# The FFN stage as one straight program, with combine weights spread by DMA, a kept transposed input and routing in batches

## The chip, the cores and the metric

The kernel runs on 1 core of a Trainium2 chip. The metric is the device time of one execution in microseconds (us). Three runs before the change took 1814.95, 1820.63 and 1825.86 us; the median is 1820.63 us. One more execution was recorded by the hardware profiler, and all rows below come from it. TensorE is written PE (PEld is its weight load), VectorE DVE, ScalarE ACT, GpSimd POOL, and SyncE, which issues the DMAs, SP.

## The reference

The input `x` has the shape (8, 1024, 128): 8192 tokens of 128 numbers. Two sublayers are applied in turn:

```
x = x + layernorm(attention(layernorm(x)))
x = x + layernorm(ffn(layernorm(x)))
```

`attention` is a gated linear attention with 8 heads of width 64, and it is not changed in its arithmetic. `ffn` is a mixture of experts. For each token h = layernorm(x):

```
logits  = h @ gate_w.T                      # 8 experts
scores  = softmax(logits)
topk_w, topk_i = top_k(scores, 2)
topk_w  = topk_w / (sum(topk_w) + 1e-20) * 2.5
combine = zeros(T, 8) with topk_w at topk_i
g = silu(h @ w_gate[e]) * (h @ w_up[e])     # each expert e, F = 176
y = sum over e of combine[:, e] * (g[e] @ w_down[e])
y = y + (silu(h @ sw_gate) * (h @ sw_up)) @ sw_down   # shared experts, width 352
```

All is float32 and must stay near float32 in precision.

## The kernel before

The 8192 tokens are cut into 16 groups of 512 (`NG = 16`, `GT = 512`). A first program does the attention of all groups with hand-written order (`PLAN`); in its last steps for each group it norms the group for the FFN (`XH2`), transposes it into `XT2` and takes the 8 logits of each token into `LG`. It ends about 1175 us into the span. The FFN stage follows; the change is in it.

**Tiles.** The 8 x 176 expert columns are laid end to end (1408 = 11 tiles of 128, `FT = 11`) and followed by the 352 shared columns (tiles of 128, 128 and 96), so a group has `NF = 14` units f = 0 to 13. A unit computes 128 hidden columns for 512 tokens.

**Precision.** A float32 factor is split into a high part, rounded to the one-pass type fp32r, and a remainder. `split3` makes a product out of three one-pass matmuls: remainder x high, high x remainder, high x high. GUH/GUL are the parts of the gate and up weights, XH/XL those of the transposed input, WDH/WDL those of the down weights, HGH/HGL those of the hidden values.

**A unit, `hidden(f)`, `unit(f)`, `down(f)`.** PE makes G (3 matmuls) and U (3). For the expert tiles one more matmul makes C: SEL (16 rows of 0 and 1) times CT (the combine weights transposed, high part and remainder in 16 rows) puts into PSUM the combine weight that each hidden row has for each token. ACT takes SG = silu(G). DVE multiplies TU = SG x U and then HG = TU x C (for the shared tiles only HG = SG x U). ACT copies HG to HGH, POOL subtracts to HGL, and PE adds the unit to Y with 3 matmuls, `LAG = 3` units later. The last two tiles of a group (`f >= SPLIT = 12`) are not split: HG is used as plain float32.

```
            nc.vector.tensor_tensor(TU[:, f % 2, :], SG[:, f % 2, :], U[f % 2][:, :], ALU.mult).then_inc(s.tu_done, 1)
            v.wait_ge(s.tu_done, f + 1)
            nc.vector.tensor_tensor(HG[:, f % (LAG + 1), :], TU[:, f % 2, :], C[f % 2][:, :], ALU.mult).then_inc(s.hg_done, 1)
```

**A group** is one block (`moe_block`): engines start it together, the last downs are drained at its end, and blocks 1 to 14 run in a hardware loop of two. During a group DVE also prepares the next one: layer norm statistics of X again, MXHAT, 24 small routing instructions (`route`, five parts after units 7 to 11), and XL; PE transposes MXHAT and the routing (CHT) into the two C banks; ACT takes XH and CT from them. And it finishes the group before: ACT copies Y to YS, PE turns it back, DVE norms it into OSUM, POOL adds it to X, SP stores it. G, U, C and Y take two PSUM banks each, all eight.

**Before group 0** a block exponentiates all logits, splits the gate and up weights (from GUR, loaded at the start of the kernel), norms and routes group 0, and loads and splits the down weights and SEL. DVE and POOL instructions are queued in the order written; a wait holds all that is behind it on that engine.

Of the kernel before, what the change touches and what calls it, by code (L numbers as in the profile page):

```python
# [13 lines left out]
P = 128  # L14
NT = 4
# [10 lines left out]
SPLIT = NF - 2  # L26
# [54 lines left out]
class AttentionSems:  # L81

    def __init__(self, sem):
# [35 lines left out]
        self.zeroed = sem("zeroed")  # L119


class MoeSems:


    def __init__(self, sem):
        self.link = sem("link")
        self.var_ready = sem("var_ready")
        self.rstd_ready = sem("rstd_ready")
        self.exp_in = sem("exp_in")
        self.exp_done = sem("exp_done")  # L130
        self.routed = sem("routed")
        self.xhat_ready = sem("xhat_ready")
        self.xt_done = sem("xt_done")
        self.ct_done = sem("ct_done")
        self.xh_ready = sem("xh_ready")
        self.g_done = sem("g_done")
        self.silu_done = sem("silu_done")
        self.u_done = sem("u_done")
        self.tu_done = sem("tu_done")
        self.y_out = sem("y_out")  # L140
        self.y_turned = sem("y_turned")
        self.hgh_done = sem("hgh_done")
        self.hgl_done = sem("hgl_done")
        self.hg_done = sem("hg_done")
        self.down_done = sem("down_done")
        self.normed = sem("normed")
        self.x_final = sem("x_final")
        self.wo_done = sem("wo_done")
        self.wo_read = sem("wo_read")
        self.xh2_ready = sem("xh2_ready")  # L150
        self.xt2_done = sem("xt2_done")
        self.xt2_ready = sem("xt2_ready")
        self.logits_done = sem("logits_done")
        self.logits_ready = sem("logits_ready")
        self.all = [self.link, self.var_ready, self.rstd_ready, self.exp_in, self.exp_done, self.routed,
                    self.xhat_ready, self.xt_done, self.ct_done, self.xh_ready, self.g_done, self.silu_done,
                    self.u_done, self.y_out, self.y_turned, self.hgh_done, self.hgl_done,
                    self.tu_done, self.hg_done, self.down_done, self.normed, self.x_final, self.wo_done,
                    self.wo_read, self.xh2_ready, self.xt2_done, self.xt2_ready, self.logits_done, self.logits_ready]
# [14 lines left out]
class Norms:  # L174

    def __init__(self, nc, s, st, mv, ve, rs, half):
        self.nc, self.s, self.st, self.mv, self.ve, self.rs, self.half = nc, s, st, mv, ve, rs, half

    def statistics(self, link, lane, src):

        nc, s = self.nc, self.s
        for t in range(NT):
            last = nc.vector.bn_stats(self.st[:, lane, t, :], src(t))
        link(last)
        for t in range(NT):
            last = nc.vector.bn_aggr(self.mv[:, lane, t, :], self.st[:, lane, t, :])
        link(last)
        nc.vector.tensor_scalar(self.ve[:, lane, :], self.mv[:, lane, :, 1], LN_EPS, None, ALU.add).then_inc(s.var_ready, 1)  # L190

    def roots(self, pool, counted, lanes):

        pool.wait_ge(self.s.var_ready, counted)
        n, lanes = len(lanes) * NT, slice(lanes[0], lanes[-1] + 1)
        self.nc.gpsimd.tensor_tensor(self.rs[:, lanes, :].rearrange("p l t -> p (l t)"), self.ve[:, lanes, :].rearrange("p l t -> p (l t)"),
                                     self.half[:, 0:n], ALU.pow).then_inc(self.s.rstd_ready, 1)

    def apply(self, v, lane, n, src, dst, tiles=range(NT)):

        v.wait_ge(self.s.rstd_ready, n)
        for t in tiles:
            last = self.nc.vector.tensor_scalar(dst(t), src(t), self.mv[:, lane, t, 0:1], self.rs[:, lane, t:t + 1], ALU.subtract, ALU.mult)  # L203
        return last

    def __call__(self, v, link, n, src, dst, lane=0):

        self.statistics(link, lane, src)
        return self.apply(v, lane, n, src, dst)


def build(nc, x, Wq, Wk, Wv, Wa, ba, Wo, gamma, beta, gate_w, w_gate, w_up, w_down, sw_gate, sw_up, sw_down,
          c_ident, c_masks, c_same, c_sel, c_rank, y):
# [3 lines left out]
    with top:  # L217
# [6 lines left out]
        def clear(engine, used):  # L224
            for s in used.all:
                engine.sem_clear(s)

# [6 lines left out]
        RANK = sbuf(top, "RANK", [P, E])  # L234

        load_first, load_rest, load_ffn, stored = sem("load_first"), sem("load_rest"), sem("load_ffn"), sem("stored")
        load_w, load_c, load_sel = sem("load_w"), sem("load_c"), sem("load_sel")

        def group_tile(g, t):
            if isinstance(g, int):  # L240
                return X[:, g * NT + t, :]
            return X[:, bass.ds(g * NT + t, 1), :].rearrange("p o d -> p (o d)")

        def group_of(tensor, g):
            return tensor[:, bass.ds(g * NT, NT), :] if not isinstance(g, int) else tensor[:, g * NT:(g + 1) * NT, :]

        def split3(out, wh, wl, xh, xl):
# [3 lines left out]
            return nc.tensor.matmul(out, wh, xh, start=False, stop=True)  # L251

# [504 lines left out]
        with moe:  # L757
# [15 lines left out]
            def norms(s):  # L773
                return Norms(nc, s, ST, MV, VE, RS, HALF)

# [384 lines left out]
```

## Time and profile before

| what | value |
|---|---|
| median of three runs | 1820.63 us (1814.95 to 1825.86) |
| the profiled execution's own time | 1818.18 us |
| its span, first to last instruction | 1816.4 us (1.8 us of the time lie outside it) |
| PE, PEld busy over the span | 1537.1 us (85%), 1166.9 us (64%) |
| DVE, ACT, POOL busy | 1208.0 us (67%), 694.9 us (38%), 706.5 us (39%) |
| mean granted PE clock | 0.919 of full speed |
| DMA over the span | 17.44 MB, mean 10 GB/s |

A row of the timeline is: start in us, length in us, engine, line, operation, output <- inputs, shapes, count, and in brackets the idle time before it with what ended it. A row of one line's view is: line, engine, operation, count, then the shortest, the median and the longest duration in ns, and the first and the last start. A row of groups has, after the first bar, busy us and mean ns of one, and after the second the idle time before them. A row of windows has the busy us of PE, PEld, DVE, ACT and POOL, each with its count, then the granted clock, the DMA share and GB/s. A matmul's end is modelled: matmuls overlap, so their cost is read from the distance of their starts. A DVE or POOL duration includes time in which the started instruction was held.

### The profile page before, as it was taken

How to read it: one execution, taken by the hardware profiler on the slowest of the kernel's cores; microseconds unless marked ns; L12 is line 12 of the kernel's file. 1: busy time of each engine (PE TensorE's matmuls, PEld its weight loads, DVE VectorE, ACT ScalarE, POOL GpSimd, SP SyncE). 2: the span in 40 equal slices, each digit the busy share in tenths (PEclk: the TensorE clock that was granted, in tenths of full speed). 3: DMA queues.
4: the chain of work that ended last, by engine and by line, in shares of the span. 5: the costliest groups of instructions: out<-in, count | busy, mean ns of one | idle time of the engine just before them, and what ended most of it. 6: DMA issues, size and time to landing. Idle time of an engine off the chain costs nothing. (4 is left out here: it accounts for less than half of the span.)

```text
span 1816.4 us, 77013 instructions
## 1 busy us (share of the span) xinstructions
PE 1537.1 (85%) x34768; PEld 1166.9 (64%) x34768; DVE 1208.0 (67%) x2710; ACT 694.9 (38%) x1145; POOL 706.5 (39%) x506
## 2 busy tenths in 40 slices
PE   4778878887877887878888777579999999999998
PEld 3566666666766766766666666556666666666665
DVE  1556666566666566556655665477888887888875
ACT  3414424324334234144243342334444444444443
POOL 4413423333243244134332431144455444454444
PEclk9788988889999989988888898689999999999999
DMA  6000000000000000000000000000000000000000
GB/s 172 4 4 4 4 5 4 4 4 4 5 4 4 4 4 3 4 3 4 4 4 4 4 4 4 23 1 7 6 6 12 6 6 6 6 6 12 6 6 12
DMA packets 18947, 17.44 MB, mean 10 GB/s; under 512 B 2672, under 2 KB 16080, under 8 KB 18656
## 3 DMA queue, kind: packets, MB, share of 16 engines
q1 hardware_dynamic: 18656, 12.92, 2.5%
q8 instruction: 261, 4.28, 1.0%
q14 instruction: 30, 0.25, 0.0%
HBM read 8.72 MB, written 4.19 MB: 7 GB/s over the span
## 5 line engine op out<-in xcount | busy, mean ns | idle before, releaser
L1018 POOL TENSOR_TENSOR HGL<-HG,HGH 128x512 fp32r<-128x512 f32 x192 | 248.8, 1299 | 298.6 <-ACT HGH L1003 298.0
L436 PE MATMUL L<-KQ 64*32 64x16 f32 x23552 | 285.2, 195 | 90.9 <-issue 87.6
L436 PEld LDWEIGHTS L<-KQ 64*32 64x32 f32 x23552 | 253.7, 112 | 167.3 <-issue 156.4
L716 DVE TENSOR_TENSOR KQ<-KQ,TT 128x1024 f32<-128x1024 f32 x192 | 266.3, 1387 | 65.6 <-PE L L436 64.3
L519 POOL TENSOR_TENSOR RS<-VE,HALF 128x4 f32<-128x4 f32 (+1 forms) x48 | 60.6, 1262 | 535.9 <-DVE VE L615 324.9
L701 DVE COPY_PREDICATED DIAG<-MASK,L 128x256 f32<-128x256 uint32 x160 | 88.6, 554 | 202.2 <-PE L L436 199.0
L998 ACT ACTIVATE SG<-G 128x512 f32<-128x512 f32 x224 | 134.0, 598 | 191.5 <-PE G L251 190.0
L1044 DVE TENSOR_TENSOR TU<-SG,U 128x512 f32<-128x512 f32 x176 | 120.3, 683 | 86.5 <-PE C L958 81.7
L1003 ACT ACTIVATE HGH<-HG 128x512 fp32r<-128x512 f32 x192 | 120.7, 629 | 86.7 <-DVE HG L1046 84.5
L249 PE MATMUL PJ<-XH,WL 128*128 128x512 f32 x192 | 93.5, 487 | 37.5 <-ACT Q L465 30.6
L1046 DVE TENSOR_TENSOR HG<-TU,C 128x512 f32<-128x512 f32 x176 | 120.9, 687 | 6.1
L519 POOL TENSOR_TENSOR RN<-N,HALF 128x32 f32<-128x32 f32 x16 | 86.8, 5428 | 89.4 <-DVE N L629 89.4
L461 ACT ACTIVATE AL<-PJ,BA 128x512 f32<-128x512 f32 x64 | 44.0, 688 | 200.4 <-PE PJ L251 200.1
L249 PE MATMUL G<-MXH,GUL 128*128 128x512 f32 x224 | 95.3, 425 | 10.3 <-PEq L936 7.7
L497 ACT ACTIVATE OT<-OB 128x512 f32<-128x512 f32 x64 | 38.3, 598 | 166.5 <-PE OB L401 165.9
L469 ACT ACTIVATE KSQ<-PJ 128x512 f32<-128x512 f32 x64 | 38.2, 597 | 161.4 <-PE PJ L251 161.4
L560 POOL TENSOR_TENSOR KQ<-Q,AL 128x1024 f32<-128x1024 f32 x32 | 90.6, 2851 | 0.0
L970 PE MATMUL Y<-HGH,WDL 128*128 128x512 f32 x192 | 90.5, 471 | 0.0
L251 PE MATMUL U<-MXH,GUH 128*128 128x512 f32 x224 | 89.2, 398 | 0.0
L251 PE MATMUL G<-MXH,GUH 128*128 128x512 f32 x224 | 88.9, 397 | 0.0
L250 PE MATMUL G<-MXL,GUH 128*128 128x512 f32 x224 | 88.4, 395 | 0.0
L249 PE MATMUL U<-MXH,GUL 128*128 128x512 f32 x224 | 88.4, 394 | 0.0
(136 smaller groups left out, 3291.2 us busy)
## 6 DMA issues: line engine op xcount, KB each, us to landing
out<-X SPq DMA_DIRECT2D x16, 256.0 KB, 2.3
GUR<-in_L_ffn_w_gate SPq DMA_DIRECT2D x1, 704.0 KB, 17.7
GUR<-in_L_ffn_w_up SPq DMA_DIRECT2D x1, 704.0 KB, 5.6
WD<-in_L_ffn_w_down SPq DMA_DIRECT2D x1, 704.0 KB, 4.8
MASK<-const_masks SPq DMA_DIRECT2D x1, 320.0 KB, 4.1
X<-in_L_attn_x SPq DMA_DIRECT2D x1, 256.0 KB, 2.8
OT<-in_L_attn_Wq SPq DMA_DIRECT2D x1, 256.0 KB, 3.0
OT<-in_L_attn_Wk SPq DMA_DIRECT2D x1, 256.0 KB, 3.8
```

What stands on the lines that cost most here:

```text
L249: nc.tensor.matmul(out, wl, xh, start=True, stop=False)
L251: return nc.tensor.matmul(out, wh, xh, start=False, stop=True)
L436: last = nc.tensor.matmul(L[b:b + wide, 2 * c + h, n * many:(n + 1) * many], k, q, start=True, stop=True)
L519: nc.gpsimd.tensor_tensor(out, base, HALF[:, 0:n], ALU.pow).then_inc(made, 1)
L560: nc.gpsimd.tensor_tensor(KQ[:, g % 2, 0, pairs_of(c), :], Q0[:, pairs_of(c), :], AL[:, pairs_of(c), :], ALU.mult).then_inc(s.qa, 1)
L716: nc.vector.tensor_tensor(kq, kq, gates, ALU.mult).then_inc(s.upd, 1)
L970: nc.tensor.matmul(out, WDL[:, f, :], HGH[:, f % (LAG + 1), :], start=(f == 0), stop=False)
L998: nc.scalar.activation(SG[0:rows, f % 2, :], G[f % 2][0:rows, :], ACT.Silu).then_inc(s.silu_done, 1)
L1003: nc.scalar.activation(HGH[:, (f - 1) % (LAG + 1), :], HG[:, (f - 1) % (LAG + 1), :], ACT.Copy).then_inc(s.hgh_done, 1)
L1018: nc.gpsimd.tensor_tensor(HGL[:, f % (LAG + 1), :], HG[:, f % (LAG + 1), :], HGH[:, f % (LAG + 1), :].bitcast(F32), ALU.subtract).then_inc ...
L1044: nc.vector.tensor_tensor(TU[:, f % 2, :], SG[:, f % 2, :], U[f % 2][:, :], ALU.mult).then_inc(s.tu_done, 1)
L1046: nc.vector.tensor_tensor(HG[:, f % (LAG + 1), :], TU[:, f % 2, :], C[f % 2][:, :], ALU.mult).then_inc(s.hg_done, 1)
```

## The change

The attention program also stores each group's XT2 to a DRAM tensor `xt_kept` (SP, and ACT's next write of XT2 waits for the store), exponentiates the logits of the first four groups and routes them in its last phases. The FFN stage becomes one block without a loop, its semaphores count through all 224 units (16 groups x 14), and a group's last downs run under the next group's first units. The input of a group comes back from `xt_kept` by DMA (two buffers XTR): no second layer norm, no MXHAT, no transposes of it; ACT makes XH and POOL XL. Routing is done for four groups (16 token tiles) at a time: batch 0 in the attention program, batches 1 to 3 on DVE in groups 1, 5 and 9, after units 8 to 12. The matmul C, SEL and the split of CT are gone: ACT takes CT (8 rows, float32), SP stores it to `ct_kept`, waits for it, and then loads each expert's row into all hidden rows of that expert, CB[:, f, :] (128 x 512 float32 for each of 11 tiles: 18 DMAs and 2816 KB a group), one group ahead, as soon as unit f of the group before has used CB. HG = TU x CB. All 14 units are split in three. The turned output has a bank of its own (YT), as the turned weights (CP).

```diff
+                    for g in range(NG):
+                        sp.wait_ge(s.evac, EVAC["x", g, 0])
+                        sp.dma_start(xt_kept[g, :, :], XT2[:, :]).then_inc(xt_stored, 16)
...
+                            if ph == NG and step == 0:
+                                first_centred()
+                            if ph == NG and 4 <= step < 4 + PARTS:
...
+                                route(v, link, KSQ[:, 0, :].rearrange("p (i t e) -> p i t e", i=4, e=E),
+                                      KSQ[:, 1, 0:4 * RT].rearrange("p (i t) -> p i t", i=4), step - 4, 0)
...
+                    def spread_weights(g, f):
+                        if g:
+                            sp.wait_ge(m.weighted, weighted(g - 1, f))
+                        for e, r, end in pieces(f):
+                            row = ct_kept[g, e:e + 1, :]
+                            row = bass.AP(tensor=row.tensor, offset=row.offset, ap=[[0, end - r], [1, GT]])
+                            sp.dma_start(CB[r:end, f, :], row).then_inc(load_cb[f], 16)
+
+                    def keep_weights(g):
+                        sp.wait_ge(m.ct_out, g + 1)
+                        sp.dma_start(ct_kept[g, :, :], CT[:, g % 2, :]).then_inc(m.ct_stored, 16)
+                        sp.wait_ge(m.ct_stored, 16 * (g + 1))
...
+                    for g in range(NG):
+                        if g + 2 < NG:
+                            load_input(g + 2)
+                        if g + 1 < NG:
+                            keep_weights(g + 1)
+                        for f in range(FT):
+                            if g + 1 < NG:
+                                spread_weights(g + 1, f)
+                            if f == 8 and g:
+                                store(g - 1)
...
-                            if f < FT:
-                                if f >= 2:
-                                    pe.wait_ge(s.hg_done, f - 1)
-
-                                last = nc.tensor.matmul(C[f % 2][:, :], SEL[:, f, :], CT[:, hf, :], start=True, stop=True)
...
-                            if f >= SPLIT:
-                                pe.wait_ge(s.hg_done, f + 1)
-                                nc.tensor.matmul(out, WD[0:rows, f, :], HG[0:rows, f % (LAG + 1), :], start=False, stop=(f == NF - 1)).then_inc(s.down_done, 1)
-                                return
...
+                    for j, (g, f) in enumerate(STEPS):
+                        hidden(j)
+                        if j >= LAG:
+                            down(j - LAG)
+                        if f == 4 and g:
+                            turn_output(g - 1)
+                        if f == 9 and g + 2 < NG:
+                            turn_weights(g + 2)
...
+                    act.wait_ge(load_ffn, 5 * 16)
+                    nc.scalar.activation(GUH[:, :, 0:cut], GUR[:, :, 0:cut], ACT.Copy).then_inc(m.guh, 1)
+                    take_weights(0)
+                    take_input(0)
...
+                        if f == 3 and g:
+                            take_output(g - 1)
+                        if f == 6 and g + 1 < NG:
+                            take_input(g + 1)
+                        if f == 11 and g + 2 < NG:
+                            take_weights(g + 2)
...
+                    for j, (g, f) in enumerate(STEPS):
+                        low(j)
+                        if f == 6:
+                            if g:
+                                roots(g - 1)
+                            if g + 1 < NG:
+                                input_remainder(g + 1)
+                        if f == 8 and g:
+                            add_normed(g - 1)
...
+                        nc.vector.tensor_tensor(TU[:, j % 2, :], SG[:, j % 2, :], U[j % 2][:, :], ALU.mult).then_inc(m.tu_done, 1)
+                        if j > LAG:
+                            v.wait_ge(m.hgl_done, j - LAG)
+                        v.wait_ge(load_cb[f], 16 * (g + 1) * len(list(pieces(f))))
+                        v.wait_ge(m.tu_done, j + 1)
+                        nc.vector.tensor_tensor(HG[:, j % (LAG + 1), :], TU[:, j % 2, :], CB[:, f, :], ALU.mult).then_inc(m.weighted, 1)
...
+                    for j, (g, f) in enumerate(STEPS):
+                        unit(j)
+                        if g:
+                            if f == 5:
+                                statistics(g - 1)
+                            elif f == 7:
+                                apply(g - 1)
+                        if g % 4 == 1 and f >= 8 and f - 8 < PARTS and (g + 3) // 4 < NG // 4:
...
+                            route(v, link, W8[:, :, :, :], R1[:, :, :], f - 8, batch)
```

## Rows read from the trace of the kernel before

**Rows 1.** Busy time by windows, a steady stretch of the FFN stage.
```profile
1240.00:1320.00 80.00, 78.92 (x306) 52.44 (x306) 67.19 (x163) 35.84 (x60) 38.10 (x29) 1.00 0.02 7
```
**Rows 2.** Waits between 1240 and 1720 us: total us, times, longest.
```profile
POOL HGL L1018 <- ACT HGH L1003: 231.9, 112, 9.1
...
PE G L249 <- PEq L936: 6.3, 12, 0.8
```
**Rows 3.** Timeline, PE: units with C, then units of the shared tiles.
```profile
1402.33 0.50 PE L970 MATMUL Y<-HGH,WDL 128*128 128x512 f32 x1
...
1405.04 0.50 PE L970 MATMUL Y<-HGH,WDL 128*128 128x512 f32 x1
...
1413.98 0.39 PE L249 MATMUL G<-MXH,GUL 128*128 128x512 f32 x1
...
1416.07 0.40 PE L249 MATMUL G<-MXH,GUL 128*128 128x512 f32 x1
```
**Rows 4.** Timeline, PE: transposes, the unsplit downs, the next block's first matmul.
```profile
1418.13 0.60 PE L850 MATMUL C<-ident,MXHAT 128*128 128x128 f32 x4
1418.49 0.48 PE L249 MATMUL G<-MXH,GUL 128*96 128x512 f32 x1
...
1421.78 1.88 PE L967 MATMUL Y<-HG,WD 128*128 128x512 f32 x4
1423.99 0.47 PE L249 MATMUL G<-MXH,GUL 128*128 128x512 f32 x1 [0.32 <-PEq L936]
```
**Rows 5.** The unsplit downs: the line's own view, and the last group's in the timeline.
```profile
L967 PE MATMUL Y<-HG,WD x64: 590/590/593, 1229.6 to 1806.7; 128*128 128x512 f32 x32, 96*128 96x512 f32 x32
...
1805.38 1.88 PE L967 MATMUL Y<-HG,WD 128*128 128x512 f32 x4
```
**Rows 6.** Groups of instructions from 1130 us on, ACT's two of a unit.
```profile
L998 ACT ACTIVATE SG<-G 128x512 f32<-128x512 f32 x224 | 134.0, 598 | 191.5 <-PE G L251 190.0
...
L1003 ACT ACTIVATE HGH<-HG 128x512 fp32r<-128x512 f32 x192 | 120.7, 629 | 86.7 <-DVE HG L1046 84.5
```
**Rows 7.** Views of single lines: POOL's and DVE's large element-wise instructions.
```profile
L716 DVE TENSOR_TENSOR KQ<-KQ,TT x192: 1207/1220/3352, 49.1 to 1138.9; 128x1024 f32<-128x1024 f32 x192
...
L1018 POOL TENSOR_TENSOR HGL<-HG,HGH x192: 1277/1295/1383, 1198.2 to 1802.6; 128x512 fp32r<-128x512 f32 x192
...
L1046 DVE TENSOR_TENSOR HG<-TU,C x176: 686/686/690, 1196.8 to 1798.6; 128x512 f32<-128x512 f32 x176
```
**Rows 8.** Timeline of the attention program, one meeting of POOL and DVE.
```profile
1133.03 2.18 POOL L544 TENSOR_TENSOR X<-X,OSUM 128x512 f32<-128x512 f32 x1 [3.57 <-DVE OSUM L604]
...
1134.49 1.80 DVE L716 TENSOR_TENSOR KQ<-KQ,TT 128x1024 f32<-128x1024 f32 x1 [0.40 <-PE L L436]
```
**Rows 9.** Norm of the output: timeline on DVE, and POOL's root line.
```profile
1429.52 0.89 DVE L185 BATCH_NORM_STATS2 MST<-Y 128x6 f32<-128x128 f32 x4
...
1430.85 1.05 DVE L190 TENSOR_SCALAR MVE<-MMV 128x4 f32<-128x4 f32 x1
...
1439.35 1.36 DVE L203 TENSOR_SCALAR OSUM<-Y,MMV,MRS 128x128 f32<-128x128 f32 x4
...
L196 POOL TENSOR_TENSOR MRS<-MVE,HALF x18: 998/1647/1648, 1178.0 to 1810.5; 128x8 f32<-128x8 f32 x14, 128x4 f32<-128x4 f32 x4
```
**Rows 10.** A routing line's own view.
```profile
L782 DVE TENSOR_TENSOR W<-W,R x96: 191/192/1283, 1184.5 to 1764.0; 128x32 f32<-128x32 f32 x96
```
**Rows 11.** DMA issues of the page: count, KB each, median us to landing.
```profile
out<-X SPq DMA_DIRECT2D x16, 256.0 KB, 2.3
...
WD<-in_L_ffn_w_down SPq DMA_DIRECT2D x1, 704.0 KB, 4.8
```
**Rows 12.** Start of the FFN stage: two timeline rows, and POOL's group WDL.
```profile
1175.09 0.34 SPq L877 DMA_DIRECT2D SELR<-const_sel  x1
...
1192.48 0.76 PE L249 MATMUL G<-MXH,GUL 128*128 128x512 f32 x1 [2.59 <-PEq L872]
...
L1013 POOL TENSOR_TENSOR WDL<-WD,WDH 128x1536 fp32r<-128x1536 f32 x1 | 3.4, 3448 | 9.6 <-POOLq L872 9.6
```

More of the change, by code:

```diff
@@ L171, in __call__ @@
         self.engine.wait_ge(self.sem, self.n)
[L174 to L209, printed above, removed]
 def build(nc, x, Wq, Wk, Wv, Wa, ba, Wo, gamma, beta, gate_w, w_gate, w_up, w_down, sw_gate, sw_up, sw_down,
-          c_ident, c_masks, c_same, c_sel, c_rank, y):
+          c_ident, c_masks, c_same, c_rank, xt_kept, ct_kept, y):
     x_g = x.rearrange("b (u t p) d -> p (b u) t d", t=NT, p=P)
@@ new lines, in down @@
+                    def down(j):
+                        g, f = STEPS[j]
+                        rows = FTILES[f][1]
+                        if j == 0:
+                            pe.wait_ge(m.wdl, 2)
+                        if f == 0 and g >= 2:
+                            pe.wait_ge(m.y_out, g - 1)
+                        pe.wait_ge(m.hgl_done, j + 1)
+                        out, high, low = Y[g % 2][:, :], HGH[0:rows, j % (LAG + 1), :], HGL[0:rows, j % (LAG + 1), :]
+                        nc.tensor.matmul(out, WDL[0:rows, f, :], high, start=(f == 0), stop=False)
+                        nc.tensor.matmul(out, WDH[0:rows, f, :], low, start=False, stop=False)
+                        nc.tensor.matmul(out, WDH[0:rows, f, :], high, start=False, stop=(f == NF - 1)).then_inc(m.down_done, 1)
@@ new lines, in statistics @@
+                    def statistics(g):
+                        v.wait_ge(m.y_turned, g + 1)
+                        for t in range(NT):
+                            last = nc.vector.bn_stats(ST[:, t, :], YT[:, t * P:(t + 1) * P])
+                        link(last)
+                        for t in range(NT):
+                            last = nc.vector.bn_aggr(MV[:, t, :], ST[:, t, :])
+                        link(last)
+                        nc.vector.tensor_scalar(VE[:, :], MV[:, :, 1], LN_EPS, None, ALU.add).then_inc(m.var, 1)
@@ L1156 @@
     out = nc.dram_tensor("out_0", (B, SEQ, D), F32, kind="ExternalOutput").ap()
-    build(nc, *args, out)
+    kept = [nc.dram_tensor(name, shape, F32, kind="Internal").ap() for name, shape in (("xt_kept", (NG, P, GT)), ("ct_kept", (NG, E, GT)))]
+    build(nc, *args, *kept, out)
     r = _run(nc, [arrays], core_ids=[0])
```

557 lines of the change are left out of this document (250 added, 307 removed).

## The prediction

> **What bounds the kernel now.** I read the windows first. In a steady stretch of the FFN stage PE is busy 78.92 of 80 us at full clock, DVE 67.2, ACT 35.8 and POOL 38.1 [rows 1]. The waits say the same from the other side: POOL waits for ACT 231.9 us in 480 us, and PE's only own wait of note is the block boundary, 0.5 us each [rows 2]. So PE's stream sets the time of a group, and every matmul slot taken out counts until another engine is late. The period: the first unsplit down starts at 1229.6 us in group 0 and at 1805.38 in group 15, so a group takes (1805.38 - 1229.6) / 15 = 38.39 us [rows 5].
>
> **PE, part by part.** The distance of equal matmuls of two successive units is 2.71 us with C and 2.09 without [rows 3]. Both have 9 other matmuls, so one slot is 2.09 / 9 = 0.232 us, and C costs 0.62 us, more than two slots. Removing 11 of them saves 6.8 us a group. The unsplit downs hold PE from 1421.78 to 1423.99, 2.21 us with the 0.32 us of the block boundary [rows 4]; six split matmuls take 6 x 0.232 = 1.39, which saves 0.8. Four transposes take 0.36 us until the next matmul starts [rows 4] and disturb the slot after; of three sets two stay: 0.4 saved. The hardware loop and its boundary go with this. PE's stream for a group becomes 38.4 - 6.8 - 0.8 - 0.4 = 30.4; built from below it is 14 x 2.09 + 2 x 0.44 = 30.1. I take 30.2.
>
> **What must keep up with 30.2.** ACT: 14 x (0.60 + 0.63) + three copies of about 0.6 = 19 us [rows 6]. POOL: 14 HGL, XL and the add at 1.295 each [rows 7] plus a root of 1.0 (the shortest of its line, the 4-column form) [rows 9] = 21.7. DVE: 11 x 2 x 0.686 + 3 x 0.686 + 2.4 for statistics (1429.52 to 1431.90) + 1.4 for the norm [rows 9] = 21.0; X's statistics, MXHAT and XL leave it. None is over 30.2 by itself.
>
> **The new contact.** HG used to read C from PSUM, and its 176 durations lie between 686 and 690 ns although POOL is at HGL half of the time [rows 7]. Now both its inputs, TU and CB, are in SBUF. The attention program has that form: L716 multiplies two SBUF tensors, and takes 1.22 us at the median but up to 3.35 [rows 7]. The meeting shown says why: POOL's add, of the same size as HGL, takes 2.18 us instead of 1.3, and the L716 that starts inside it at 1134.49 takes 1.80, ending 1.08 after POOL's end at 1135.21 [rows 8]. One of them is held while the other reads; about 0.14 us of start-up overlaps. So HG and POOL now exclude each other. Per unit that is 0.69 + 1.30 = 1.98 us at most and some 1.7 at least, against PE's 2.09: it fits, with nothing to spare. Per group it is 21.7 + 11 x 0.69 = 29.3 at most, against 30.2.
>
> The Trainium skill (SBUF — State Buffer, "Who interferes with whom") says that a DVE instruction with two SBUF inputs contends with a GpSimd instruction that reads SBUF and that the loser blocks until the other is over; by this rule alone each HG could wait a whole HGL, the lockstep rival below. The trace agrees on the blocking, with the 3.35 us against 1.22.
>
> **Where it does not fit.** I follow a unit from the start of its G, with the durations above and hops of 0.03 to 0.08. U is ready at 1.6, TU runs to 2.3, HG to 3.0, HGH waits for SG of the next unit and ends at 4.2, HGL at 5.5; the down wants it at 3 x 2.09 + 1.39 = 7.6. Slack 2.1. But HGL of the unit before runs just when HG wants to start; HG then ends at 4.1, and the following units end HGL between 5.6 and 6.6: about 1 us of slack is left, and PE still isn't stopped. In units 5 to 9 come the extras: statistics (2.4 on DVE, whose last instruction was already held to 1.05 by POOL [rows 9]), a root and XL on POOL after unit 6 (2.3), the norm on DVE after 7 (1.4), the add on POOL after 8 (1.3): 7.4 us on a cycle with 0.1 to 0.4 us to give per unit. Walked through in order, HGL of unit 6 comes 0.3 us after PE wants it, unit 7 behind root and XL a further 1.4, unit 8 behind the norm 1.0, unit 9 behind the add 0.9. So PE, and all units queued behind that down, lose 3.6 us. Bounds: nothing, if these run side by side; 5.4 us, if only the 2 us of slack come off the 7.4. Units 11 to 13 need no CB, and the slack returns. 15 groups x 3.6 = 54 us.
>
> **Routing.** One batch has 21 DVE instructions with 4 times the columns; 0.19 us for 32 columns [rows 10] gives about 0.30 for 128, 6.3 us. 13 have two SBUF inputs, and one was held to 1.28 [rows 10]; with six POOL instructions in those five units I add 6 x 1.0. DVE then needs 6.3 + 6 + 5.6 for its units = 17.9 us where PE takes 10.4 + 0.4 and has 2 of the stall above: 5 too much, less 1 of slack. 3 batches x 4 = 12 us (0 to 24). Batch 0 lies beside the attention's last phases, where DVE mostly waits; I cost it at nothing, about 7 us if that cover is gone. The `xt_kept` stores cost nothing either: ACT's copy of the next XT2, and the ACT copies queued behind it, now wait for a store, but a 256 KB one lands in 2.3 us [rows 11] and has a whole group of the attention for it.
>
> **DMA and SP.** 2816 KB a group. `w_down`'s 704 KB land in 4.8 us [rows 11]; at that rate 4 x 4.8 = 19 us, under 30.2 and a group ahead. 21 DMA issues at about 0.34 [rows 12] are 7 us on SP, which has nothing else; SP's own wait for the stored weights holds only loads of the next group. HG's new wait for its load would hold all of DVE's later units, and with them the banks of U; with a group of lead I cost it at nothing. Bounds: the queue overlaps everything (nothing), or each of the 18 loads waits out its own 2.3 us [rows 11], 41 us a group.
>
> **Start and end.** The FFN stage's first issue is at 1175.09 and its first G at 1192.48 [rows 12]. Now G needs only GUH's first columns, the kept input (about 3 us), XH 0.6 and XL 1.3: about 1180. Then PE stops before unit 2 for GUL: `w_down` is issued third, lands near 1182, DVE casts it (about 1, an estimate), then two GUL remainders of 1504 columns (1.7 to 2.0 each by 0.686 for 512) and WDL on POOL (3.45 [rows 12]) exclude each other: 1189.9. With some 2 us at the low clock (the first G took 0.76 there, 0.47 in the steady part [rows 4, 12]) and 2.8 of matmuls already done, that is a steady start at 1189.1; before, 1807.26 - 16 x 38.39 = 1193.0. 4 us gained. At the end the last HGL chain adds 1.0, and the add moves from DVE (0.69) to POOL (1.3): 0.6; the 9.1 us behind PE's end (1807.26 to the span's 1816.4 [rows 5]) stay.
>
> **The sum.** 1189.1 + 16 x 30.2 + 54 + 12 + 10.7 = 1749.0 of span, against 1816.4: -67.4. The profiled execution's time was 1818.2, 2.4 below the median of 1820.6; against the median it is 1753.
>
> **Rivals.** (1) PE alone decides: HG and POOL settle into gaps and the extras hide. For it: each engine's sum is under 30.2. Against: 29.3 of exclusive time with clumps. Without the 54 and the 12: span 1683, time about 1687 to 1710. Chance 0.2. (2) Lockstep: every HG waits for the HGL before it, and the loop HG 0.55, HGH 0.63, HGL 1.30 and 0.11 of hops makes 2.59 us a unit: 11 x 2.59 + 3 x 2.09 + 0.9 = 35.7 a group, 1189.1 + 571 + 12 + 10.7 = 1783, time 1787. Against: after HG the next HG is asked for 0.64 us later, HGL 0.74 later, so HG should win. Chance 0.1. (3) Slower: the spreading DMAs become the bound. All rows of one load read the same 2 KB of DRAM; no row shows such a load. It decides from 38.5 us a group, 75 GB/s, on; if the loads run one after another, 41 us or more, 1189 + 16 x 41.4 + 22 = 1873. Against: 704 KB landed in 4.8 us, which one load after another in 2 KB rows could hardly do. Chance 0.12 with 0.03 for ending near no change. The Trainium skill (DMA: Bandwidth & Descriptors, "Latency and other measured facts") gives 103 GB/s for copies whose rows alias in HBM; by it 2816 KB would take an estimated 28 us, just hidden, and no run here shows it yet.
>
> **How the numbers follow.** The forecast (stalls of 2 to 5 us a group, 1715 to 1785) has 0.55. I predict 1753. The range reaches down to rival 1's point, 1687, and up past rival 2, to 1800; it leaves out rival 3 and a little on either side. This kernel's times differ by 0.3% each way, so 0.5% (9 us) is about what tells a change: faster 0.85, within 0.03, slower 0.12.
>
> **What would show it.** Distance of successive G starts 2.09 in units 0 to 4, and longer in 6 to 9; HG's durations spread from 0.69 up to 2, with POOL's; PE waiting for HGL in units 6 to 9 and for DVE during batches; a group period near 33.8; first G near 1180 with a gap before unit 2. HG waiting for a DMA would be rival 3, a period of 30.2 rival 1, a distance of 2.6 in all units rival 2. A lower granted clock than 1.0 in the steady stretch would be a cost that I left out.

## The result and the profile after

| | before | after |
|---|---|---|
| median time (both on one chip, 4 runs each) | 1821.5 us | 1745.7 us |
| lowest to highest | 1814.95 to 1825.86 | 1741.97 to 1749.44 |
| profiled execution: time, span | 1818.2, 1816.4 | 1744.0, 1742.2 |
| FFN stage: first SP issue to the span's end | 641.3 | 570.1 |
| a group, plain / with a routing batch | 38.4 / 38.4 | 33.3 / 38.3 |

The ratio is 0.9587, with a 95% interval of 0.955 to 0.9624: 76 us faster, 7 us below the 1753 that was predicted. The times of the stage and of a group are the ones to compare: the attention program ahead of the FFN stage, whose arithmetic did not change, ended 3 us earlier in the execution after (1172.1 against 1175.1), and up to 33 us later than that in runs below that have the same attention program.

The page's engine sums, and the largest of the combine weights' loads in its list of DMA issues:

```profile
PE 1439.4 (83%) x34560; PEld 1151.0 (66%) x34560; DVE 1108.2 (64%) x2190; ACT 698.0 (40%) x1178; POOL 805.3 (46%) x553
...
CB<-ct_kept SPq DMA_DIRECT2D x64, 256.0 KB, 3.3
```
The windows of two stretches of the FFN stage (length, then busy time of PE, weight loads, DVE, ACT and POOL, granted clock, DMA share, GB/s):

```profile
1240.00:1320.00 80.00, 70.19 (x299) 52.54 (x298) 60.20 (x102) 39.75 (x71) 56.66 (x40) 1.00 0.32 101
1400.00:1480.00 80.00, 75.45 (x330) 58.09 (x329) 55.58 (x97) 42.01 (x75) 58.83 (x42) 1.00 0.35 107
```
Against [rows 1], PE has lost its full row: 70 to 75 of 80 us, still at full clock. DVE is down by 7 to 12 us, POOL up by some 20. No engine is full any more, so what sets the end is the order of work, and that is seen in the waits. The waits from 1240 to 1690 us (total, times, longest):

```profile
PEld Y L907 <- POOL HGL L1002: 29.3, 37, 1.1
PEld U L197 <- DVE TU L1054: 28.6, 19, 3.1
DVE OSUM L1041 <- POOL MRS L990: 28.1, 13, 2.2
PE U L197 <- DVE TU L1054: 20.4, 19, 2.7
```
Before, PE waited for little beside its block boundary [rows 2]. Now it waits for POOL's HGL and DVE's TU, and DVE waits for POOL's root. One plain group shows where. PE's timeline, each row the first matmul of a unit's gate, up or down (unit 7 begins at 1439.18); the bracket is the idle time and who ended it:

```profile
1439.18 0.39 PE L197 MATMUL G<-MXH,GUL 128*128 128x512 f32 x1
...
1441.27 0.39 PE L197 MATMUL G<-MXH,GUL 128*128 128x512 f32 x1
...
1443.36 0.39 PE L197 MATMUL G<-MXH,GUL 128*128 128x512 f32 x1
...
1445.06 0.50 PE L907 MATMUL Y<-HGH,WDL 128*128 128x512 f32 x1 [0.15 <-POOL HGL L1002]
...
1446.22 0.48 PE L197 MATMUL G<-MXH,GUL 128*128 128x512 f32 x1
...
1448.04 0.50 PE L197 MATMUL U<-MXH,GUL 128*128 128x512 f32 x1 [0.87 <-DVE TU L1054]
...
1449.53 0.40 PE L197 MATMUL G<-MXH,GUL 128*128 128x512 f32 x1
...
1451.64 0.50 PE L907 MATMUL Y<-HGH,WDL 128*128 128x512 f32 x1 [0.57 <-POOL HGL L1002]
...
1454.59 0.50 PE L907 MATMUL Y<-HGH,WDL 128*128 128x512 f32 x1 [0.59 <-POOL HGL L1002]
...
1457.47 0.39 PE L197 MATMUL G<-MXH,GUL 128*128 128x512 f32 x1
```
Units 7 and 8 take 2.09 us each, as the prediction had it. Units 9 to 12 take 2.86 (with the transposes in it), 3.31, 2.91 and 2.95, and then it is 2.08 again. The four stops come to 2.2 us; the slot after each is longer too (0.33 instead of 0.23). What DVE and POOL did in the same time:

```profile
1440.20 0.82 DVE L1034 TENSOR_SCALAR MVE<-MMV 128x4 f32<-128x4 f32 x1
...
1446.02 1.36 DVE L1041 TENSOR_SCALAR OSUM<-YT,MMV,MRS 128x128 f32<-128x128 f32 x4 [2.16 <-POOL MRS L990]
```
```profile
1443.18 1.83 POOL L1002 TENSOR_TENSOR HGL<-HG,HGH 128x512 fp32r<-128x512 f32 x1 [2.18 <-ACT HGH L954]
1444.97 1.01 POOL L990 TENSOR_TENSOR MRS<-MVE,HALF 128x4 f32<-128x4 f32 x1
1445.96 1.28 POOL L986 TENSOR_TENSOR MXL<-XTR,MXH 128x512 fp32r<-128x512 f32 x1
1447.21 1.27 POOL L1002 TENSOR_TENSOR HGL<-HG,HGH 128x512 fp32r<-128x512 f32 x1
```
The root's input is ready at 1441.0. The root stands behind the HGL of unit 6 in POOL's queue; POOL sits idle for 2.18 us until that HGL's input comes, runs it, and does the root only at 1444.97. That input is late because DVE has the statistics (1438.88 to 1441.02) ahead of unit 6's TU and HG. DVE, which has the norm next in its own queue, stands still for 2.16 us until then; TU of the following unit comes late, and so does everything behind it.

The views of single lines (shortest, median and longest duration in ns) show the contact on SBUF:

```profile
L1002 POOL TENSOR_TENSOR HGL<-HG,HGH x224: 1267/1294/1847, 1189.2 to 1730.0; 128x512 fp32r<-128x512 f32 x112
L1059 DVE TENSOR_TENSOR HG<-TU,CB x176: 691/694/3444, 1185.1 to 1722.7; 128x512 f32<-128x512 f32 x176
L1052 DVE TENSOR_TENSOR HG<-SG,U x48: 671/684/690, 1209.8 to 1728.3; 128x512 f32<-128x512 f32 x32, 96x512 f32<-96x512 f32 x16
```
HG with both inputs in SBUF takes up to 3.44 us at the start of the stage, beside POOL's WDL, and up to 2.23 in the steady part; 80 of the 176 take over 0.75 us. The shared-expert form of HG (L1052), with U in PSUM, never leaves 671 to 690 ns, and HG with C in PSUM did not either [rows 7]. A second SBUF input is not the only way into the contact: MVE, a TENSOR_SCALAR with one input in SBUF, takes 0.81 us or more in every group and 0.17 at the end, when POOL is idle.

The turned output's transposes start once a group, so their distance is the period. In PE's timeline, two plain groups with a routing group between them:

```profile
1329.68 0.60 PE L880 MATMUL YT<-ident,YS 128*128 128x128 f32 x4
...
1362.96 0.60 PE L880 MATMUL YT<-ident,YS 128*128 128x128 f32 x4
...
1401.29 0.60 PE L880 MATMUL YT<-ident,YS 128*128 128x128 f32 x4
...
1434.58 0.60 PE L880 MATMUL YT<-ident,YS 128*128 128x128 f32 x4
```
33.28, 38.33 and 33.29 us. "Period" below is this distance, and "stage" the time from SP's first issue of the FFN stage to the end of the span.

### The profile page after: what moved, and what is told of

Read it like the earlier page. It is cut to its first block and busy times, and to the rows that moved or that the text cites. A ratio compares the mean times of both kernels' runs of the same rounds, so it can differ in the third digit from the quotient of the medians.

```text
span 1742.2 us, 76040 instructions
## 1 busy us (share of the span) xinstructions
PE 1439.4 (83%) x34560; PEld 1151.0 (66%) x34560; DVE 1108.2 (64%) x2190; ACT 698.0 (40%) x1178; POOL 805.3 (46%) x553
## 5 line engine op out<-in xcount | busy, mean ns | idle before, releaser
L1002 POOL TENSOR_TENSOR HGL<-HG,HGH 128x512 fp32r<-128x512 f32 x224 | 329.3, 1482 | 154.6 <-ACT HGH L954 141.7
L712 DVE TENSOR_TENSOR KQ<-KQ,TT 128x1024 f32<-128x1024 f32 x192 | 279.3, 1456 | 65.6 <-PE L L427 63.1
L954 ACT ACTIVATE HGH<-HG 128x512 fp32r<-128x512 f32 x224 | 141.3, 631 | 165.5 <-DVE HG L1059 149.9
L1059 DVE TENSOR_TENSOR HG<-TU,CB 128x512 f32<-128x512 f32 x176 | 172.2, 978 | 24.4 <-DVE TU L1054 1.5
L1054 DVE TENSOR_TENSOR TU<-SG,U 128x512 f32<-128x512 f32 x176 | 119.9, 681 | 42.3 <-PE U L199 38.7
L197 PE MATMUL PJ<-XH,WL 128*128 128x512 f32 x192 | 93.3, 486 | 37.8 <-ACT Q L456 30.7
L197 PE MATMUL U<-MXH,GUL 128*128 128x512 f32 x224 | 93.7, 418 | 27.2 <-DVE TU L1054 23.1
L490 ACT ACTIVATE OT<-OB 128x512 f32<-128x512 f32 x64 | 38.3, 599 | 167.8 <-PE OB L392 167.2
L460 ACT ACTIVATE KSQ<-PJ 128x512 f32<-128x512 f32 x64 | 38.3, 598 | 162.1 <-PE PJ L199 162.1
L556 POOL TENSOR_TENSOR KQ<-Q,AL 128x1024 f32<-128x1024 f32 x32 | 89.5, 2816 | 0.6 <-ACT Q L456 0.6
L198 PE MATMUL U<-MXL,GUH 128*128 128x512 f32 x224 | 89.5, 399 | 0.0
```

The source lines that it names most:

```text
L197: nc.tensor.matmul(out, wl, xh, start=True, stop=False)
L198: nc.tensor.matmul(out, wh, xl, start=False, stop=False)
L712: nc.vector.tensor_tensor(kq, kq, gates, ALU.mult).then_inc(s.upd, 1)
L954: nc.scalar.activation(HGH[0:rows, j % (LAG + 1), :], HG[0:rows, j % (LAG + 1), :], ACT.Copy).then_inc(m.hgh_done, 1)
L1002: nc.gpsimd.tensor_tensor(HGL[0:rows, j % (LAG + 1), :], HG[0:rows, j % (LAG + 1), :], HGH[0:rows, j % (LAG + 1), :].bitcast(F32), ALU.sub ...
L1054: nc.vector.tensor_tensor(TU[:, j % 2, :], SG[:, j % 2, :], U[j % 2][:, :], ALU.mult).then_inc(m.tu_done, 1)
```

## The experiments

Twelve kernels ran. The table gives their periods; a ratio is against the kernel before on the same chip. Stage lengths are of the profiled execution.

| kernel | period, plain | with routing | stage | ratio (95%) |
|---|---|---|---|---|
| before | 38.2, 38.7 in turn | same | 641.3 | 1 |
| after | 33.28 | 38.3 | 570.1 | 0.9587 (0.955 to 0.9624) |
| e2: TU in PSUM | 31.4 | 36.6 | 540.4 | 0.9473 (0.9426 to 0.9519) |
| e3: POOL's extras spread | 30.5 to 30.7 | 35.3 to 35.6 | 530.2 | 0.9377 (0.9334 to 0.9419) |
| e4: routing over two groups | 33.3 | 35.6 and 35.6, or 36.0 and 35.6 | 568.7 | 0.958 (0.9527 to 0.9633) |
| e5: weights spread once | 33.3 | 38.3 | 569.0 | 0.9601 (0.9564 to 0.9638) |
| e6: e2, e3, e4 and the start | 30.12 | 33.4 and 31.7 | 515.9 | 0.9284 (0.9238 to 0.9329) |
| e10: e6, routing at idle units | 30.12 | 32.46 and 30.5 | 509.8 | 0.927 (0.9226 to 0.9313) |
| e9: e10 without e2 | 30.1 to 30.7 | 33.0 to 33.4 and 31.7 | 522.3 | 0.9327 (0.9287 to 0.9367) |
| e1: before, C in two units | 37.6, 38.1 | same | 623.2 | 0.9901 (0.9869 to 0.9933) |
| e8: e1 without routing | 35.1, 35.5 | none | 589.7 | one run |
| e8b: before without routing | 38.2, 38.7 | none | 647.7 | one run |
| e11: e10 and 16-row matmuls | 36.88 | 36.88 | 611.9 | one run |
| e12: e10 and 128-row matmuls | 32.61 | 32.61 | 540.6 | one run |

A stage holds its start as well, in which PE runs at half clock for a time that differs: from 1200 to 1210 us the granted clock was 0.52 in e8b and 1.00 before, so e8b's longer stage says nothing of the routing. The periods are the safer measure.

**What the stall is made of: e2 and e3.** e2 takes HG's contact with POOL away: TU goes into U's own PSUM bank, so that HG reads one operand from there.

```diff
-nc.vector.tensor_tensor(TU[:, j % 2, :], SG[:, j % 2, :], U[j % 2][:, :], ALU.mult).then_inc(m.tu_done, 1)
+nc.vector.tensor_tensor(U[j % 2][:, :], SG[:, j % 2, :], U[j % 2][:, :], ALU.mult).then_inc(m.tu_done, 1)
...
-nc.vector.tensor_tensor(HG[:, j % (LAG + 1), :], TU[:, j % 2, :], CB[:, f, :], ALU.mult).then_inc(m.weighted, 1)
+nc.vector.tensor_tensor(HG[:, j % (LAG + 1), :], U[j % 2][:, :], CB[:, f, :], ALU.mult).then_inc(m.weighted, 1)
```
U's next matmul then waits for HG of two units earlier instead of TU, so the bank is held longer.

> The changed kernel with TU written back into U's PSUM bank instead of SBUF, so that HG reads one PSUM and one SBUF operand; PE's next use of that bank waits for HG instead of TU. All is computed. Theory port: HG and HGL exclude each other only because both inputs of HG lie in SBUF; then all HG durations return to 0.69 us, no HGL is stretched to 1.83, and the 3.1 us a group that PE loses fall to 1 or less: period 33.3 to about 31, 1746 - 15 x 2.3 = about 1710. Rival queue order: PE loses these 3.1 us because the root, XL, the norm and the add are queued in front of HGL and HG in units 5 to 8, whatever the port does; then the period stays near 33 and the time within 10 us of 1746. Rival bank: U's bank is held 0.7 us longer, and PE waits for it instead: 1746 or slower.

e3 leaves the contact and changes POOL's queue alone: the root stands ahead of unit 6's HGL, and XL and the add come after units 9 and 11.

```diff
-                        low(j)
-                        if f == 6:
-                            if g:
-                                roots(g - 1)
-                            if g + 1 < NG:
-                                input_remainder(g + 1)
-                        if f == 8 and g:
-                            add_normed(g - 1)
+                        if f == 6 and g:
+                            roots(g - 1)
+                        low(j)
+                        if f == 9 and g + 1 < NG:
+                            input_remainder(g + 1)
+                        if f == 11 and g:
+                            add_normed(g - 1)
```

> The changed kernel with POOL's extra work moved: the root ahead of HGL of unit 6 (where POOL only waits), XL from behind unit 6 to behind unit 9, the add from behind unit 8 to behind unit 11. All is computed, and HG still reads CB and TU from SBUF. Theory queue order: the clump in units 6 to 8 is gone, DVE doesn't wait 2.2 us for the root in front of the norm, and the period falls from 33.3 to 31 or less: about 1746 - 15 x 2.3 = 1712. Theory port: the sum of exclusive time a group (29 us) and the meetings of HG and HGL stay, so at most the 2.2 us of the wait in part: period 32 to 33, 1725 to 1746.

Measured: e2 takes 1.9 us off the period, e3 2.7, and both together (e6) 3.16. PE still waits 19.6 us for HG at U's bank in e2 (1240 to 1690 us; 20.4 for TU in the kernel after), so the longer hold may be a part of what e2 leaves. The line views of e2:

```profile
L1005 POOL TENSOR_TENSOR HGL<-HG,HGH x224: 1262/1291/1352, 1190.0 to 1701.3; 128x512 fp32r<-128x512 f32 x112
L1062 DVE TENSOR_TENSOR HG<-U,CB x176: 690/692/694, 1186.7 to 1694.8; 128x512 f32<-128x512 f32 x176
```
and of e3:

```profile
L1002 POOL TENSOR_TENSOR HGL<-HG,HGH x224: 1268/1297/1852, 1195.4 to 1695.8; 128x512 fp32r<-128x512 f32 x112
L1058 DVE TENSOR_TENSOR HG<-TU,CB x176: 691/820/3436, 1191.2 to 1689.0; 128x512 f32<-128x512 f32 x176
```
In e2 the held instructions are gone on both sides; in e3 they are as long as before, and yet e3 gains more. So the contact is real and only part of the stall; the rest is the queue. In e2 the norm still waits for the root (the waits, 1240 to 1690 us):

```profile
DVE OSUM L1044 <- POOL MRS L993: 22.7, 14, 1.6
```
and in e3's waits of the same stretch that line no longer appears. The two overlap, since 1.9 + 2.7 is more than 3.16: a late HG matters where the cycle has no slack, and either remedy gives slack back. e3 moved the root, XL and the add together; no run has one of them alone.

**What C cost, and what it hid: e11, e12, e1, e8, e8b.** e11 puts C's price back alone into the fastest kernel (e10, below): a single-pass matmul with 16 rows of weights and 512 columns into each expert unit's G bank, ahead of the gate's matmuls. e12 has the same with 128 rows.

```diff
+                        if f < FT:
+                            nc.tensor.matmul(G[j % 2][:, :], GUH[0:16, 0, cols], XH[0:16, g % 2, :], start=True, stop=True)
                         split3(G[j % 2][0:rows, :], GUH[:, 0, cols]
```

> The two-group routing version with one matmul more in each expert unit, with 16 rows of weights and 512 columns, into G's bank ahead of G's own first matmul, which overwrites it; all is still computed. It puts back C's place in PE's stream without C's other effects. Theory: a 16-row matmul among 128-row ones costs 0.62 us, 11 x 0.62 = 6.8 us a group: period 30.1 to 36.9. Rival: it costs its slot, 0.232: 2.6 us a group, 32.7.

> As the run above, with 128 rows of weights in the added matmul. Theory: a full-height matmul costs one slot, 11 x 0.232 = 2.6 us a group: period 32.7. If it, too, costs 0.62 (36.9), the number of rows is not what made C dear.

The narrow matmul costs (36.88 - 30.12) / 11 = 0.615 us and the full one (32.61 - 30.12) / 11 = 0.226. C's cost of 0.62, read off [rows 3], holds, and it is the small height of its weights that made it dear. PE's timeline of e11, the narrow one in its neighbours:

```profile
1402.74 0.39 PE L914 MATMUL Y<-HGH,WDH 128*128 128x512 f32 x1
1403.06 0.49 PE L894 MATMUL G<-MXH,GUH 16*128 16x512 f32 x1
1403.48 0.50 PE L197 MATMUL G<-MXH,GUL 128*128 128x512 f32 x1
1403.82 0.39 PE L198 MATMUL G<-MXL,GUH 128*128 128x512 f32 x1
1404.05 0.40 PE L199 MATMUL G<-MXH,GUH 128*128 128x512 f32 x1
```
and of e12:

```profile
1403.12 0.40 PE L914 MATMUL Y<-HGH,WDH 96*128 96x512 f32 x1
1403.35 0.39 PE L894 MATMUL G<-MXH,GUH 128*128 128x512 f32 x1
1403.58 0.40 PE L197 MATMUL G<-MXH,GUL 128*128 128x512 f32 x1
```
The steps around the narrow one are 0.32, 0.42 and 0.34 where the full one has 0.23: the steps into and out of it are longer, and the one after as well.

e1 does the opposite in the kernel before: C's matmul stays in two units of eleven, and the other nine multiply by what lies in the C banks, so their combine weights are left out.

```diff
-                            if f < FT:
-                                if f >= 2:
-                                    pe.wait_ge(s.hg_done, f - 1)
+                            if f < 2:
```

> The kernel before, with the matmul C made only in units 0 and 1 of a group; units 2 to 10 multiply by what lies in the C banks, so their combine weights are left out. Nothing else is changed: no DMA, no new order, no CB. Theory PE stream: each C costs the 0.62 us read between unit distances (2.71 against 2.09), 9 of them 5.6 us a group, 16 groups 89 us: 1821 - 89 = 1732, and the group period falls from 38.4 to 32.8. Rival one slot: C costs only its own slot of 0.232 us, 2.1 us a group, 33 us in all: 1788. Rival DVE: with X's statistics, MXHAT, routing and XL still on DVE (33 us a group), DVE takes over as the bound and the period stops near 34 to 35: about 1760.

e8 takes the routing of groups 1 to 15 out as well, but for part 4's writes of CHT, and e8b takes it out of the kernel before with its eleven C.

```diff
+                if isinstance(g, int) and g == 0:
+                    pass
+                elif part < 4:
+                    return
```

> The kernel before with C only in units 0 and 1 (as in the first of these experiments) and, on top of it, without the routing instructions of groups 1 to 15 but the last two of each: those groups use group 0's combine weights. In the first experiment the period fell only from 38.4 to 37.8 us although PE's stream lost 5.6. Theory DVE takes over: DVE's order (statistics twice, MXHAT held by POOL, 24 routing instructions) was close behind PE; taking some 5.5 to 8 us of it away as well lets the period fall to 33 to 34. Rival: C's slots were never worth 0.62 us each, so the period stays at 37 to 38 with the routing gone as well.

> The kernel before with all C matmuls, but without the routing instructions of groups 1 to 15 (the last two of each stay): those groups use group 0's combine weights. Theory: PE is busy 78.9 of 80 us there, so relief of DVE alone gives nothing: period 38.2 to 38.7 as before. Rival: DVE already set part of the period: 36 to 37.

e1 was a miss: nine C at 0.615 are 5.5 us of PE a group, and the period fell by 0.6. Its windows and waits (1400 to 1480, and 1240 to 1700):

```profile
1400.00:1480.00 80.00, 71.56 (x296) 50.85 (x297) 68.21 (x162) 36.13 (x64) 40.22 (x31) 1.00 0.02 7
```
```profile
PEld U L249 <- DVE TU L1041: 51.2, 53, 1.5
...
PE U L249 <- DVE TU L1041: 31.2, 36, 1.1
```
PE now idles and waits for TU: DVE, with routing, the input's statistics and the normalizing in its queue, is late at once; its timeline has no gap from 1399.8 to 1422.7 us. Routing by itself costs nothing where PE is full (e8b has the periods of before). Both cuts together give 3.2 us, to 35.1 and 35.5 where 33 to 34 was expected; that is neither 0.6 + 0 nor the 5.5 of C, and PE still waits for TU (14.9 us in 340). So C has no price of its own: its 6.8 us can be had only once other work of DVE is out of the way. How much of the rest hangs on the second statistics, MXHAT and XL, or on the block boundary, no run separates.

**The DMA rival: e5.** The spreading of the weight rows for all groups but the first goes, and with it DVE's waits for these loads; the later groups multiply by group 0's weights.

```diff
-                            if g + 1 < NG:
-                                spread_weights(g + 1, f)
```

> The changed kernel with CB loaded for group 0 only; the later groups multiply by those weights, so the other groups' combine weights are left out, with 15 x 18 loads and 41 MB of DMA. The store of the transposed weights stays. My account: the loads are a group ahead and hidden, so the time stays at 1746 within 0.3%. Rival DMA: part of PE's 3.3 us a group is HG held by a late load or by DMA writes into SBUF; then it falls by up to 15 x 3 = 45 us, to about 1700.

The windows from 1240 to 1640 us, after and then e5:

```profile
1240.00:1640.00 400.00, 365.60 (x1551) 277.94 (x1550) 294.74 (x496) 202.95 (x361) 283.29 (x198) 0.99 0.32 100
```
```profile
1240.00:1640.00 400.00, 365.94 (x1562) 278.79 (x1561) 298.06 (x507) 202.63 (x360) 281.41 (x197) 0.99 0.05 16
```
DMA goes from 100 to 16 GB/s, and the period stays at 33.3. The loads are hidden altogether.

**The batches: e4, e6, e10, e9.** A batch costs 38.33 - 33.28 = 5.05 us in its group. I took it that its five parts stand too close, and e4 spaced them over two groups.

```diff
-                        if g % 4 == 1 and f >= 8 and f - 8 < PARTS and (g + 3) // 4 < NG // 4:
+                        at = [(1, 10), (1, 12), (1, 13), (2, 1), (2, 3)]
+                        if (g % 4, f) in at and g // 4 + 1 < NG // 4:
```

> The changed kernel with the five routing parts of a batch put behind units 10, 12 and 13 of its group and units 1 and 3 of the next, instead of behind units 8 to 12 in a row. All is computed. Theory clump: a batch costs 5 us of PE (38.3 against 33.3) because 6.3 us of DVE work plus its waits come in five successive units right behind the norm and the add; spaced out it costs 0 to 2: 3 batches, 9 to 15 us less, 1746 to about 1734. Rival: the work itself is too much for DVE wherever it lies; then the 5 us only move to other groups and the time stays within 4 us.

That fell: two groups now take 2.3 to 2.7 us more each, 4.6 to 5.0 in place of 5.05. The cost had only been moved. e6 puts e2, e3 and e4 together, and the gate and up remainders ahead of `w_down`'s cast at the start.

> The changed kernel with four edits together, all of it computed: TU in U's PSUM bank (no meeting of HG and HGL), POOL's root, XL and add moved apart, the routing parts spaced, and at the start of the stage the rest of GUL ahead of the cast of the down weights. Theory: what is left is PE's stream, 30.2 us a group, with no batch cost; from the 33.3 and 38.3 measured that is 15 x 3.1 + 3 x 5 = 61 us, and 3 us more at the start: about 1682. If spreading the extras alone already gives all (30.6 measured), the PSUM bank adds at most 0.4 us a group, and its longer hold may cost: 1685 to 1695.

Plain groups run at 30.12, PE's own stream by the prediction's count (30.1), and the batch still costs 3.3 + 1.6. In such a group DVE's timeline has hardly a gap from 1367 to 1397 us, and small instructions with two SBUF inputs are held until the POOL instruction beside them ends:

```profile
1372.77 1.30 DVE L208 TENSOR_TENSOR W<-W,RANK 128x128 f32<-128x128 f32 x1
...
1377.85 1.27 DVE L208 TENSOR_TENSOR R<-R 128x16 f32<-128x16 f32 x1
```
e10 changes only the places: four of the five parts come in units 11 and 13, which are of the shared expert and need no CB, of two groups:

```diff
-                        at = [(1, 10), (1, 12), (1, 13), (2, 1), (2, 3)]
+                        at = [(0, 11), (0, 13), (1, 11), (1, 13), (2, 1)]
```

> The version with all four edits, with the routing parts of a batch spread further: behind units 11 and 13 of the two groups before (where DVE has no second product and is idle 1.4 us a unit) and unit 1 of the third. All is computed. A batch has cost 5 us of PE in every version so far (33.3 to 38.3, 31.4 to 36.6, 30.6 to 35.5, and 3.3 + 1.6 when spread over two groups), so the port and POOL's queue are not it. Theory room: DVE idles some 7 us a group in the 30.1 us version and a batch needs 6.3 plus its waits for POOL, 10 to 12, so it must lie in at least two groups' idle; then the period is 30.1 to 30.5 in every group, 3 x 5 = 15 us less than 1693: 1678. Rival latency: each part stops PE about 1 us wherever it is put; then the sum stays within 4 us of 1693.

> The same as the run above, but TU stays in SBUF, so that HG and HGL still exclude each other. All is computed. Theory: 11 x 0.69 + 21.7 = 29.3 us of exclusive time fits under 30.1 once nothing lies in a clump, so the period is 30.5 as with the extras spread, 15 x 0.4 = 6 us above the run with TU in PSUM, and more in the groups with routing, whose two-input instructions join the same queue: 1685 to 1695. If the meeting of HG and HGL matters as much as its 1.9 us alone: 15 x 1.9 = 28 us above, about 1706.

The batch falls to 2.3 + 0.4 = 2.7 us, not to nothing. In e11 and e12, where PE takes longer in every unit, the same batch costs nothing at all. So it is a matter of how much DVE has to spare beside PE. In e10's group from 1376.1 us, PE waits for HG at U's bank 0.55 us (1401.39) and 1.24 (1407.10) right behind a batch's last two parts, four of whose instructions POOL holds to 0.85 to 1.39 us; what holds the whole 2.7 us was not separated. e9 shows what TU in PSUM is still worth once the queues are in order: 0 to 0.5 us in a plain group and 0.5 to 1.2 in a routing one, 8.7 us over the 15 periods (12.5 of the stage, whose start differs too).

The fastest are e6 and e10, at 0.928 and 0.927: another 3% off the kernel after, and not told apart by their times.

## Why the prediction was right, and where it was off

By its own terms (predicted, measured):

| term | predicted | measured |
|---|---|---|
| PE's stream, 16 groups | 16 x 30.2 = 483.2 | 16 x 30.12 = 481.9 (e6, e10) |
| stall, 15 groups | 15 x 3.6 = 54 | 15 x (33.28 - 30.12) = 47.4 |
| three batches | 12 | 3 x 5.05 = 15.2 |
| start and end of the stage | 14.0 + 10.7 = 24.7 | the rest of 570.1: 25.6 |
| the stage | 573.9 | 570.1 |

With the attention's 3 us these make the 1742.2 of span against 1749.0. The misses have both signs (the stall 6.6 us too high, the batches 3.2 too low), so the sum is nearer than its terms.

**Attention, at nothing.** Nothing shows against it: from 50 to 1140 us PE ran 31490 matmuls in the execution after and 31489 before, at the same mean granted clock of 0.89, and the attention ended 3 us earlier. Its end scatters so much between executions that a few us could hide in it.

**PE's stream.** Right in each piece that a run could separate: the 2.09 us of a unit without C, C's 0.62 (0.615 in e11), and the sum, which e6 and e10 reach.

**The stall.** Right in place and nearly in size; its reason was half of it. The walk had HGL of units 6, 8 and 9 come 0.3, 1.0 and 0.9 us late for their downs; PE waited 0.15, 0.57 and 0.59. Unit 7's 1.4 became 0.87 at the U ahead of its down, where the late TU stopped PE first. As the downs follow three units behind, the distances grow in units 9 to 12, and not in 6 to 9, as the last part of the prediction put it.

The walk laid this to extras on a cycle without slack, with HG and POOL excluding each other. The exclusion is there: the Trainium skill (SBUF — State Buffer, "Who interferes with whom") has DVE instructions with two SBUF inputs contend with GpSimd's reads, and those with at most one stay clear outside DVE's 2-port modes. The trace agrees, with 691 to 3444 ns for HG with two and 690 to 694 with one (e2). MVE, with one, is held (0.81 us or more, 0.17 beside an idle POOL); that may be the exception, but no run here shows an instruction's mode. But taking HG out of the exclusion gives 1.9 us of 3.16, and mending the queue's order, with the exclusion left, 2.7. The step "root and XL on POOL after unit 6" counted the root as 1.0 us of work. What it costs is its place: it waits for an HGL whose input isn't there yet, with POOL idle for 2.18 us, and DVE stands still for 2.16 us in front of the norm. The walk has no such wait of DVE, so that it still came to 3.6 us for 3.16 is luck in part.

**Routing.** Predicted at 4 a batch, measured 5.05, by the mechanism told: in the timeline below, from the batch at 1378 us in the kernel after, instructions of 0.29 us are held to 1.08 to 1.28 by POOL, and U's next matmul waits 2.64 us for TU. Five of the batch's 21 instructions are held, 4.8 us in all, where the prediction allowed 6.0; one of the five is a TENSOR_SCALAR with one input (1.30 us, and 0.17 in e6).

```profile
1380.20 1.08 DVE L208 TENSOR_TENSOR W<-W,R 128x128 f32<-128x128 f32 x1
1381.32 1.23 DVE L208 TENSOR_TENSOR W<-W,RANK 128x128 f32<-128x128 f32 x1
1382.58 0.29 DVE L209 TENSOR_REDUCE R<-W 128x16 f32<-128x128 f32 x1
```
```profile
1383.97 0.50 PE L197 MATMUL U<-MXH,GUL 128*128 128x512 f32 x1 [2.64 <-DVE TU L1054]
```
The prediction named a lower granted clock as a cost that it left out. It came in two of the three batches, about PE's long stop for TU (2.64 us up to 1383.97 in the second): 0.50, or 1.2 GHz, from 1384.9 to 1388.4 and from 1521.5 to 1528.3 us. The first batch ran at full clock; with 38.32, 38.33 and 38.55 us for the three groups the low clock cost some 0.2 us at most.

**DMA and SP at nothing.** Right: the loads land in 2.6 to 3.3 us, and e5 gains nothing without them. The rival that the spreading decides falls with that. From 1184 to 1187 us in the kernel after, when group 0's spreading loads run alone, the DMA is full (share 1.01) at 260 GB/s. The 103 GB/s of the Trainium skill (DMA: Bandwidth & Descriptors, "Latency and other measured facts") is for row pitches of 4 and 8 MiB, with aliasing as the page's inference; it is no limit to these loads, which read one row again and again: e10's window, too, with 112 GB/s at a DMA share of 0.38, is above it.

```profile
1300.00:1640.00 340.00, 336.22 (x1489) 267.42 (x1488) 252.84 (x462) 195.34 (x346) 240.43 (x191) 1.00 0.38 112
```

**Start and end.** The first G came 4.7 us after the stage's first issue (4.9 predicted), and unit 2 at 12.3 (14.8 predicted). The order of the cover differed: both GUL remainders went ahead of WDL, which was held to 6.79 us. The end took 9.9 us behind PE's last down, against 9.1 + 0.6. That unit 2 came 2.5 us early and the row of the table is still 0.9 us over has a reason in the clock: after PE's stop for GUL the granted clock was 0.50 until 1193.8, and the 18 matmuls from unit 2 on that started by then came 0.43 us apart instead of 0.23, some 3.6 us (an estimate, 18 x 0.2) where the prediction had 2.

**The other rivals.** PE alone (30.2) is what e6 and e10 reach and the kernel after doesn't. Lockstep (2.59 us in each unit) isn't seen: units without extras take 2.08 to 2.09.

## What to carry to other kernels

An engine that is full hides what its neighbours would cost. Taking a part of its work off shows only as much as the next engine's queue allows (here 0.6 us of 5.5), so price a change as a whole and walk the cycle unit by unit. A short instruction that another engine waits for should not stand in a queue behind one whose own input is late: moving the root, XL and the add in POOL's queue was worth 2.7 us of 33.3 for no work saved. Where DVE's intermediate result has a free PSUM bank, writing it there keeps the next DVE instruction out of POOL's way.

## What the runs showed that I had not expected

- A matmul with 16 rows of weights among full ones costs 0.615 us for 512 columns, one with 128 rows 0.226 (e11, e12); the matmul after the narrow one is late too.
- Even the smallest DVE instructions with two SBUF inputs are held for most of a POOL instruction: one of 128x16 elements took 1.27 us in e6, its like in the kernel after 0.18. TENSOR_SCALARs with one SBUF input are held as well (128x16: 1.30 us in the kernel after, 0.17 in e6).
- The two GUL remainders (3.35 us together) held WDL on POOL to 6.79 us at the start (a slightly smaller WDL took 3.45 before [rows 12]), and WDL then held the first HG to 3.44: the contact goes both ways.
- The attention program, the same code in the kernel after and its variants, ended between 1170 and 1205 us in their executions (before and its variants: 1174 to 1183), which is why stages and periods are compared here rather than spans. Why it scatters is open.
